# Four buffers of four key tiles for turned probabilities, in place of three buffers of six

## The chip, the core and the metric

The kernel runs on one core of one Trainium2 chip. A core has a matrix engine (TensorE, PE in the profile; PEld is its weight load), VectorE (DVE), ScalarE (ACT), GpSimd (POOL) and SyncE (SP), which run their own instruction streams and wait for each other by semaphores. The metric is the device time of one execution in microseconds (us), lower is better. Before the change the median of three runs is 974.43 us (974.11 to 976.95).

## The reference

One transformer block on 2048 tokens of 128 channels. What is computed, cut to its core:

```python
latent_kv = x @ w_kv_down                      # 2048 x 128
k, v = split(latent_kv @ w_kv_up)              # 16 heads of 64
q = x @ w_q                                    # 16 heads of 64
att = softmax(causal(q @ k.T * 64 ** -0.5))    # 2048 x 2048 for each head
x = layernorm(x + (att @ v) @ w_out)
gate, y = fp4(x) @ fp4(w_gate).T, fp4(x) @ fp4(w_up).T   # 352 wide
x = layernorm(x + fp4(silu(gate) * y) @ fp4(w_down).T)
```

`fp4` rounds blocks of 16 numbers to a grid of eight magnitudes and scales them back.

## The kernel before, in words

The 16 heads are worked on as eight pairs (p = 0 to 7). The two heads of a pair lie in the two halves of the partitions. The 2048 queries are cut into 16 tiles of 128, and two tiles form a group (g = 0 to 7). Group g needs 2g + 2 key tiles of 128 keys, because of the causal mask. Per pair and group the steps are:

- **S** (`scores`, L880, matmuls L889 and, for the mask, L894 and L897): one query tile against a chunk of up to 512 keys, both heads, into two PSUM banks. DVE takes the row maximum of each bank (`chunk_max`, L716), then ACT takes the exponential of each bank (`exp_chunk`, L616) and frees it.
- When all chunks of a group are done, DVE works out row factors (L723 to L745) and POOL scales the probabilities in place (`scale_rows`, L565).
- **T** (`turn`, L901, L914): transposes of the probabilities of up to two key tiles, into two banks. A bank is copied to a buffer `turned` by DVE (L709) or ACT (L602), the other bank by either of the two.
- **M** (`times_values`, L919, L933): the turned probabilities of one run of key tiles times the values, added up in the bank `y_ps`.
- **O** (`project_out`, L939, L947): the group's result, copied out by ACT (L659), times the output weights, into one bank; DVE adds it to the residual (L817).
- **P** and **V** (L866, L876): projections to queries and keys, and to values, once per pair.

In the last pair each finished group goes on into the normalisation and the feed-forward part (L990 to L1015 on PE, L759 to L778, L836 and L844 on DVE), which runs on after the attention has ended.

A group's key tiles are cut into runs by `runs(g)`: a run is what one M step takes, and one run fills one `turned` buffer.

```python
def runs(g):
    out, j, n = [], 0, GT * g + GT
    while j < n:
        m = min(MAX_RUN, n - j)
        if n - j - m == 2 and m == MAX_RUN:
            m -= 2
```

With `MAX_RUN = 6` the runs of the groups 0 to 7 are 2; 4; 6; 4+4; 6+4; 6+6; 6+4+4; 6+6+4 tiles. That is 15 M steps per pair. The buffers rotate: run n writes buffer n modulo `BUFFERS`, and its T steps wait for the M step of run n - `BUFFERS` (`run_before`, L161).

Seven PSUM banks form a ring (`RING = 7`). S, T, P and V take the next two banks of the ring, O the next one. A step that wants a bank waits on PE until the reader of the bank's use seven places before has finished (`wait_free`, L448). `y_ps` is outside the ring.

No order of instructions is written by hand. `lay_out` (L245) is a list scheduler that runs when the kernel is built: every step has a cost in ns, an engine, what it must come after, and a rank; the scheduler puts the steps in a row per engine, and may put a copy on ACT or on DVE. It charges `CHANGE = 140` ns where PE changes between its three ways of cutting the array ("half": S and T, which use half the rows; "column": M, O, P and V, which use half the columns; "full"). All engines then run their rows strictly in that order. So `BUFFERS` and `MAX_RUN` do not only set sizes: they change the whole order on all four engines.

Of the kernel before, what the change touches and what calls it, by code (L numbers as in the profile page):

```python
# [24 lines left out]
GQ = GT * P  # L25
BANK = 512
RING = 7
BUFFERS = 3
FF = 352
BLK = 16  # L30
FFK = [(0, 128), (128, 128), (256, 96)]
# [12 lines left out]
SEQUENCE = [(p, g) for p in range(PAIRS) for g in ORDERS_OF_PAIRS[p]]  # L44
PLACE = {pg: n for n, pg in enumerate(SEQUENCE)}
PROJECTIONS = [("q", 0), ("k", 0), ("q", 1), ("k", 1)]
MAX_RUN = 6

BUFFER = {0: 0, 1: 1, 2: 0, 3: 1, 4: 2, 5: 3, 6: 2, 7: 3}

# [10 lines left out]
# [7 lines that stand above are left out]
# [93 lines left out]
def run_before(key):  # L161

    n = RUN_NUMBER[key] - BUFFERS
    return RUN_KEYS[n] if n >= 0 else None
# [163 lines left out]
def block_kernel(nc, x, w_kv_down, w_kv_up, w_q, w_out, w_gate, w_up, w_down, out):  # L328
# [3 lines left out]
    with ExitStack() as ctx:  # L332
        def sb(name, shape, dt=F32):
            return ctx.enter_context(nc.sbuf_tensor(name, shape, dt))
# [15 lines left out]
        for g in (2, 3, 6, 7):  # L350
            probs_of[g] = probs_of[g - 2]
        turned = [sb(f"turned{k}", [P, MAX_RUN * 2 * GQ]) for k in range(BUFFERS)]
        yT = [sb(f"yT{k}", [P, GQ]) for k in range(2)]
# [114 lines left out]
        def turned_of(p, g, k):  # L468
            return turned[RUN_NUMBER[(p, g, k)] % BUFFERS]

# [600 lines left out]
```

## Time and profile before

| | before |
|---|---|
| median of three runs | 974.43 us |
| the profiled execution | 976.93 us |
| its span (first to last instruction) | 975.1 us |
| PE busy | 875.3 us, 90% |
| DVE busy | 715.3 us, 73% |
| ACT busy | 664.8 us, 68% |
| POOL busy | 428.8 us, 44% |
| TensorE clock granted, mean | 0.96 of full speed |
| one pair of heads (pairs 1 to 6) | 104.0 us each |

The span starts at 0. The first pair's scores begin at 38.6 us, pair 1 begins at 126.3 us, each of the pairs 1 to 6 takes 104.0 us, pair 7 begins at 748.0 us, the last row maximum ends at 879.2 us, and the last M of the attention ends at 904.4 us. Then the rest of the feed-forward part follows to 975.1 us. Busy time of PE is modelled, since matmuls are pipelined, so waits are best read from the starts of two steps that follow each other. Every f32 matmul of S, M, O, P and V stands twice in the trace, the transposes of T once: an M step of six key tiles is x24, one of four x16.

### The profile page before, as it was taken

What the parts mean: (1) busy time and instruction counts of PE and PEld (TensorE: products, weight loads), DVE (VectorE), ACT (ScalarE), POOL (GpSimd) and SP (SyncE); (2) the same over time, 40 slices, a digit from 0 to 9 for tenths busy, and PEclk for the clock granted to TensorE, in tenths of its full rate; (3) what the DMA queues carried; (4) which work ended last, traced back from release to release, by engine and by line L of the source; (5) the groups of instructions that cost most, each with busy time, mean ns of one, the idle gap of its engine ahead of it and who ended that gap; (6) DMA issues with size and microseconds to landing.
All of it is one profiled execution on the core that took longest, in us unless ns stands there. A gap on an engine that the chain in (4) does not pass through costs nothing.

```text
span 975.1 us, 25144 instructions
## 1 busy us (share of the span) xinstructions
PE 875.3 (90%) x9993; PEld 551.9 (57%) x9993; DVE 715.3 (73%) x1589; ACT 664.8 (68%) x1858; POOL 428.8 (44%) x704
## 2 busy tenths in 40 slices
PE   6679999999999999999999999999999988889663
PEld 2446556655655566555665566556664745557443
DVE  1577777787787777886688777876777599878774
ACT  4477766776677766875688667776777588786432
POOL 0064263456345544435343634563454309727131
PEclk9789999999999999999999999999999999999865
DMA  3000000000000000000000000000000000000000
GB/s 86 4 2 1 2 7 7 1 2 7 1 8 1 5 3 7 2 2 7 8 2 2 7 7 3 1 7 3 7 2 2 3 4 2 1 7 7 6 17 11
DMA packets 10115, 6.46 MB, mean 7 GB/s; under 512 B 784, under 2 KB 10000, under 8 KB 10000
## 3 DMA queue, kind: packets, MB, share of 16 engines
q1 hardware_dynamic: 9088, 4.31, 1.6%
q8 instruction: 81, 1.33, 0.6%
q10 hardware_dynamic: 912, 0.54, 0.2%
q14 instruction: 34, 0.28, 0.1%
HBM read 3.75 MB, written 1.05 MB: 5 GB/s over the span
## 4 chain that ended last, share of the span: by engine, by line
PE 76%; DVE 10%; POOL 5%; ACT 4%; issue 3%; DMA 1%; SPq 0%; ACTq 0%; POOLq 0%; DVEq 0%
PE y_ps L933 23%; PE bank L889 22%; PE bank L914 14%; PE bank L866 6%; POOL probs L565 4%; DVE negmax L716 4%; PE bank L876 3%; PE bank L947 3%; ACT probs L616 2%; DVE turned L709 2%; PE bank L1015 1%; PE bank L997 1%; POOL x_lat L578 1%; DVE ffn L778 1%; DMA resid<-in_L_attn_x_dram 1%
## 5 line engine op out<-in xcount | busy, mean ns | idle before, releaser
L565 POOL TENSOR_SCALAR probs<-probs,scales 128x512 f32<-128x512 f32 (+3 forms) x640 | 392.6, 636 | 436.3 <-DVE scales L745 417.1
L616 ACT ACTIVATE probs<-bank,negmax 128x512 f32<-128x512 f32 (+3 forms) x640 | 392.8, 630 | 32.6 <-DVE negmax L716 27.3
L716 DVE TENSOR_REDUCE negmax<-bank 128x1 f32<-128x512 f32 (+3 forms) x640 | 353.1, 602 | 60.0 <-PE bank L897 38.2
L889 PE MATMUL bank<-kT,qT 64*128 64x512 f32 (+3 forms) x1280 | 308.6, 564 | 13.3 <-ACT probs L616 7.8
L933 PE MATMUL y_ps<-turned,v 128*64 128x256 f32 (+1 forms) x2304 | 256.2, 371 | 1.9 <-DVE turned L709 1.3
L709 DVE COPY turned<-bank 128x512 f32<-128x512 f32 (+1 forms) x288 | 185.0, 655 | 70.8 <-PE bank L914 69.7
L914 PEld LDWEIGHTS bank<-ident,probs 64*128 64x128 f32 x4352 | 168.8, 142 | 112.4 <-issue 99.8
L602 ACT COPY turned<-bank 128x512 f32<-128x512 f32 (+1 forms) x288 | 157.6, 564 | 100.3 <-PE bank L914 98.1
L914 PE MATMUL bank<-ident,probs 64*128 64x64 f32 x4352 | 191.9, 230 | 32.1 <-issue 20.4
L933 PEld LDWEIGHTS y_ps<-turned,v 128*64 128x64 f32 x2304 | 158.9, 137 | 100.9 <-issue 31.2
L616 ACT ACTIVATION_READ_ACCUMULATOR probs<-bank,negmax 128x1 f32 x640 | 134.5, 210 | 0.0
L889 PEld LDWEIGHTS bank<-kT,qT 64*128 64x128 f32 x1280 | 104.2, 191 | 43.0 <-issue 27.3
L659 ACT COPY yT<-y_ps 128x256 f32<-128x256 f32 x64 | 24.1, 377 | 44.2 <-PE y_ps L933 43.5
L947 PEld LDWEIGHTS bank<-w_op,yT 128*64 128x64 f32 x512 | 28.1, 137 | 34.3 <-issue 29.4
L947 PE MATMUL bank<-w_op,yT 128*64 128x128 f32 x512 | 41.8, 284 | 0.2
L709 DVE COPY v<-bank 128x512 f32<-128x512 f32 x16 | 11.1, 692 | 29.6 <-PE bank L876 29.6
L876 PE MATMUL bank<-w_vp,x_lat 128*64 128x128 f32 x512 | 31.3, 283 | 0.0
L876 PEld LDWEIGHTS bank<-w_vp,x_lat 128*64 128x64 f32 x512 | 30.1, 144 | 0.4 <-issue 0.4
L866 PE MATMUL bank<-x_lat,w_kp 128*64 128x512 f32 x128 | 30.2, 592 | 0.0
L866 PE MATMUL bank<-x_lat,w_qp 128*64 128x512 f32 x128 | 30.2, 592 | 0.0
L1005 PE MATMUL bank<-ident,x_lat 128*128 128x128 f32 (+1 forms) x48 | 10.1, 360 | 21.6 <-POOL x_lat L578 21.2
L570 POOL TENSOR_TENSOR rstd<-veps,neg_half 128x2 f32<-128x2 f32 x16 | 11.9, 743 | 38.3 <-DVE veps L793 38.3
(96 smaller groups left out, 534.7 us busy)
## 6 DMA issues: line engine op xcount, KB each, us to landing
resid<-in_L_attn_x_dram SPq DMA_DIRECT2D x2, 512.0 KB, 5.2
out_dram<-ffn SPq DMA_DIRECT2D x8, 128.0 KB, 1.8
w_qp<-in_L_attn_w_q_dram SPq DMA_DIRECT2D x8, 64.0 KB, 2.0
w_kp<-in_L_attn_w_kv_up_dram SPq DMA_DIRECT2D x8, 64.0 KB, 2.1
w_vp<-in_L_attn_w_kv_up_dram SPq DMA_DIRECT2D x8, 64.0 KB, 2.0
w_op<-in_L_attn_w_out_dram SPq DMA_DIRECT2D x8, 64.0 KB, 1.9
probs<-in_L_ffn_w_down_dram ACTq DMA_DIRECT2D x1, 176.0 KB, 5.7
probs<-in_L_ffn_w_gate_dram ACTq DMA_DIRECT2D x1, 128.0 KB, 3.9
```

Source lines behind the costliest of these rows:

```text
L565: pool.tensor_scalar(row, row, scales[:, g, t, h, c:c + 1], 1.0, ALU.mult, ALU.mult).then_inc(rows_scaled, 1)
L602: return act.copy(to, frm)
L616: act.activation(probs_of[g][:, t, h, a:a + m], banks[bank_of(use, h)][:, 0:m], ACT.Exp, bias=negmax[:, g, t, h, c:c + 1], scale=1.0, accu ...
L659: act.copy(yT[b][:, :], y_ps[:, 0:GQ]).then_inc(y_copied, 1)
L709: return dve.tensor_copy(to, frm)
L716: dve.tensor_reduce(negmax[:, g, t, h, c:c + 1], banks[bank_of(use, h)][:, 0:m], AX.X, ALU.max, negate=True).then_inc(max_ready, 1)
L866: ins = pe.matmul(banks[to[k]][cols, :], lhs[:, cols], rhs[:, a:a + BANK], start=True, stop=True)
L876: ins = pe.matmul(banks[bank_of(it, t // 4)][a:a + HEAD, (t % 4) * P:(t % 4 + 1) * P], latT[:, j * P + a:j * P + a + HEAD], w_vp[:, :], st ...
L889: ins = pe.matmul(into[h][:, 0:m], qT[rows, i * P:(i + 1) * P], kT[rows, a:a + m], start=True, stop=not end)
L914: ins = pe.transpose(banks[bank_of(it, half)][:, at:at + HEAD], probs_of[g][rows, t, h, j * P:(j + 1) * P], ident[rows, rows])
L933: ins = pe.matmul(y_ps[h * HEAD:(h + 1) * HEAD, lo:GQ], v[:, j, h * HEAD:(h + 1) * HEAD], turned_of(p, g, k)[:, a:a + GQ - lo], start=(j = ...
L947: ins = pe.matmul(banks[bank_of(it)][a:a + HEAD, t * P:(t + 1) * P], yT[place % 2][:, t * P + a:t * P + a + HEAD], w_op[:, :], start=True, ...
```

## The change

Two constants. A buffer holds four key tiles where it held six, and there are four of them where there were three, so the buffers hold 16 tiles in all where they held 18. The runs of the groups 0 to 7 become 2; 4; 2+4; 4+4; 4+2+4; 4+4+4; 4+4+2+4; 4+4+4+4 tiles, which is 20 M steps per pair instead of 15. The matmuls, transposes, copies and exponentials are the same in number and shape.

```diff
-BUFFERS = 3
+BUFFERS = 4
...
-MAX_RUN = 6
+MAX_RUN = 4
```

What moves is the order. The rows below are PE's, word for word: line, operation, output and inputs, shape, count.

PE at the start of a pair (pairs 2 to 6), behind the projections: L914 is T of the pair before (32 rows are two T steps), L889 with 512, 128 or 256 columns is S of this pair, L933 is M (x12 is six key tiles). Before:

```order
L914 MATMUL bank<-ident,probs 128x64 x32
L889 MATMUL bank<-kT,qT 128x512 x2
L914 MATMUL bank<-ident,probs 128x64 x16
L889 MATMUL bank<-kT,qT 128x512 x2
L914 MATMUL bank<-ident,probs 128x64 x16
L889 MATMUL bank<-kT,qT 128x128 x2
L894 MATMUL bank<-tables_b 128x64 x2
L897 MATMUL bank<-tables_b 128x64 x2
L933 MATMUL y_ps<-turned,v 64x256 x12
```

and now:

```order
L914 MATMUL bank<-ident,probs 128x64 x32
L889 MATMUL bank<-kT,qT 128x512 x2
L914 MATMUL bank<-ident,probs 128x64 x16
L889 MATMUL bank<-kT,qT 128x512 x2
L933 MATMUL y_ps<-turned,v 64x256 x8
L914 MATMUL bank<-ident,probs 128x64 x16
L889 MATMUL bank<-kT,qT 128x128 x2
L894 MATMUL bank<-tables_b 128x64 x2
L897 MATMUL bank<-tables_b 128x64 x2
L914 MATMUL bank<-ident,probs 128x64 x16
L889 MATMUL bank<-kT,qT 128x512 x2
L933 MATMUL y_ps<-turned,v 64x256 x8
```

The first M step, of six tiles, stood behind four T and three S steps. It is now of four tiles and stands behind three T and two S steps, and the next one of four follows after two T and two S steps more.

PE near the end of a pair, where the transposes of groups 6 and 2 alternate with the last scores of groups 7 and 3. Before:

```order
L914 MATMUL bank<-ident,probs 128x64 x16
L889 MATMUL bank<-kT,qT 128x512 x2
L933 MATMUL y_ps<-turned,v 64x256 x8
L914 MATMUL bank<-ident,probs 128x64 x12
L889 MATMUL bank<-kT,qT 128x512 x2
L914 MATMUL bank<-ident,probs 128x64 x16
L889 MATMUL bank<-kT,qT 128x512 x2
L933 MATMUL y_ps<-turned,v 64x256 x6
L933 MATMUL y_ps<-turned,v 64x128 x2
L914 MATMUL bank<-ident,probs 128x64 x16
L889 MATMUL bank<-kT,qT 128x512 x2
```

and now:

```order
L933 MATMUL y_ps<-turned,v 64x256 x12
L914 MATMUL bank<-ident,probs 128x64 x16
L889 MATMUL bank<-kT,qT 128x512 x2
L914 MATMUL bank<-ident,probs 128x64 x12
L889 MATMUL bank<-kT,qT 128x512 x2
L914 MATMUL bank<-ident,probs 128x64 x16
L889 MATMUL bank<-kT,qT 128x512 x2
L894 MATMUL bank<-tables_b 128x64 x2
L897 MATMUL bank<-tables_b 128x64 x2
L914 MATMUL bank<-ident,probs 128x64 x16
L889 MATMUL bank<-kT,qT 128x512 x2
L933 MATMUL y_ps<-turned,v 64x256 x6
```

Two M steps of four tiles with two T and two S steps between them have become one M of six tiles (two runs of four and two together), four T and four S steps in a row, and an M step of four.

PE in pair 7, after the values' projection: L947 is O. Before, a part of a run of 14 S steps:

```order
L947 MATMUL bank<-w_op,yT 64x128 x4
L889 MATMUL bank<-kT,qT 128x512 x2
L889 MATMUL bank<-kT,qT 128x128 x2
L894 MATMUL bank<-tables_b 128x64 x2
L897 MATMUL bank<-tables_b 128x64 x2
L889 MATMUL bank<-kT,qT 128x512 x2
L889 MATMUL bank<-kT,qT 128x256 x2
L894 MATMUL bank<-tables_b 128x64 x2
L897 MATMUL bank<-tables_b 128x64 x2
L889 MATMUL bank<-kT,qT 128x512 x4
L889 MATMUL bank<-kT,qT 128x384 x2
L894 MATMUL bank<-tables_b 128x64 x2
```

and now, at the same scores (group 5):

```order
L889 MATMUL bank<-kT,qT 128x512 x2
L914 MATMUL bank<-ident,probs 128x64 x16
L889 MATMUL bank<-kT,qT 128x512 x2
L914 MATMUL bank<-ident,probs 128x64 x16
L889 MATMUL bank<-kT,qT 128x512 x2
L894 MATMUL bank<-tables_b 128x64 x2
L897 MATMUL bank<-tables_b 128x64 x2
L933 MATMUL y_ps<-turned,v 64x256 x6
L933 MATMUL y_ps<-turned,v 64x128 x2
L947 MATMUL bank<-w_op,yT 64x128 x4
L914 MATMUL bank<-ident,probs 128x64 x16
L947 MATMUL bank<-w_op,yT 64x128 x4
```

The scores of groups 2, 5 and 3 stood in one row ahead of the first transposes of group 4; they now alternate with those transposes, with M and with O.

In all, a pair of the pairs 2 to 6 has 98 stretches of one kind of step on PE where it had 95, and 34 changes between "half" and "column" where it had 32. DVE takes 294 of the copies to `turned` and ACT 282, where both took 288.

## Rows read from the trace of the kernel before

**Rows 1.** The page, part 1: busy us, share of the span, instructions.
```profile
PE 875.3 (90%) x9993; PEld 551.9 (57%) x9993; DVE 715.3 (73%) x1589; ACT 664.8 (68%) x1858; POOL 428.8 (44%) x704
```

**Rows 2.** Busy time by stretch: pair 3. Stretch, length, busy by engine, clock, DMA.
```profile
334.35:438.34 103.99, 99.99 (x1218) 61.93 (x1216) 78.64 (x170) 75.28 (x216) 48.43 (x82) 1.00 0.02 4
```

**Rows 3.** Timeline of PE, start of pair 3: start us, us, instruction, idle before.
```profile
340.47 1.08 PE L889 MATMUL bank<-kT,qT 64*128 64x512 f32 x4
341.39 0.66 PE L914 MATMUL bank<-ident,probs 64*128 64x64 f32 x16
341.88 1.08 PE L889 MATMUL bank<-kT,qT 64*128 64x512 f32 x4
343.45 0.71 PE L914 MATMUL bank<-ident,probs 64*128 64x64 f32 x16 [0.49 <-issue]
344.07 0.49 PE L889 MATMUL bank<-kT,qT 64*128 64x128 f32 x4
```

**Rows 4.** Timeline of all engines around the wait that ends at 343.42.
```profile
342.57 0.69 ACT L616 ACTIVATE probs<-bank,negmax 128x512 f32<-128x512 f32 x1
342.81 0.68 DVE L709 COPY turned<-bank 128x512 f32<-128x512 f32 x1
343.15 0.20 ACT L616 ACTIVATION_READ_ACCUMULATOR probs<-bank,negmax 128x1 f32 x1
343.24 0.69 ACT L616 ACTIVATE probs<-bank,negmax 128x512 f32<-128x512 f32 x1
...
343.42 0.60 PEld L914 LDWEIGHTS bank<-ident,probs 64*128 64x128 f32 x16 [1.29 <-issue]
```

**Rows 5.** Timeline of PE, later in pair 3: two other kinds of wait.
```profile
389.03 0.66 PE L947 MATMUL bank<-w_op,yT 128*64 128x128 f32 x8
390.25 0.71 PE L914 MATMUL bank<-ident,probs 64*128 64x64 f32 x16 [0.57 <-issue]
...
409.80 0.69 PE L914 MATMUL bank<-ident,probs 64*128 64x64 f32 x16
410.96 1.13 PE L889 MATMUL bank<-kT,qT 64*128 64x512 f32 x4 [0.48 <-DVE turned L709]
```

**Rows 6.** Timeline of PE in pair 3: an M of six tiles and one of four.
```profile
393.73 1.10 PE L889 MATMUL bank<-kT,qT 64*128 64x512 f32 x4
394.76 2.81 PE L933 MATMUL y_ps<-turned,v 128*64 128x256 f32 x24
397.50 0.59 PE L914 MATMUL bank<-ident,probs 64*128 64x64 f32 x12
...
420.17 1.95 PE L933 MATMUL y_ps<-turned,v 128*64 128x256 f32 x16
422.04 0.59 PE L914 MATMUL bank<-ident,probs 64*128 64x64 f32 x12
```

**Rows 7.** The page, part 5: all M steps: busy, mean ns, idle before them.
```profile
L933 PE MATMUL y_ps<-turned,v 128*64 128x256 f32 (+1 forms) x2304 | 256.2, 371 | 1.9 <-DVE turned L709 1.3
```

**Rows 8.** Busy time by stretch, pair 7.
```profile
748.00:790.00 42.00, 40.98 (x546) 27.68 (x544) 25.17 (x57) 21.90 (x60) 16.91 (x29) 1.00 0.01 3
790.00:809.00 19.00, 14.81 (x90) 6.36 (x87) 18.79 (x44) 19.00 (x64) 2.89 (x5) 1.00 0.00 1
```

**Rows 9.** Timeline of PE: first S of the run of 14, and the T behind it.
```profile
790.79 1.13 PE L889 MATMUL bank<-kT,qT 64*128 64x512 f32 x4 [0.43 <-ACT probs L616]
...
808.95 1.22 PE L914 MATMUL bank<-ident,probs 64*128 64x64 f32 x32 [1.84 <-POOL probs L565]
```

**Rows 10.** Groups of DVE by form, 878 to 975 us: busy, mean ns, idle before.
```profile
L778 DVE SCALAR_TENSOR_TENSOR ffn<-ffn 128x704 f32<-128x704 f32 x6 | 5.7, 950 | 0.1
L709 DVE COPY turned<-bank 128x512 f32<-128x512 f32 x9 | 5.7, 679 | 0.9 <-PE bank L914 0.9
L836 DVE TENSOR_TENSOR x_lat<-bank,x_lat 128x352 f32<-128x352 f32 x10 | 5.2, 517 | 2.0 <-ACT x_lat L672 1.9
```

## The prediction

> **What bounds the kernel now.** I read the busy times first. PE is busy for 90% of the span, DVE for 73%, ACT for 68%, POOL for 44% [rows 1]. The shares by stretch say more. In a middle pair PE is busy for 99.99 of 103.99 us at the full clock, 2.4 GHz, while DVE has 78.6 and ACT 75.3 [rows 2]. So for six pairs, 624 of 975 us, PE's own row of work sets the time, and only two things can shorten it: less time per step, or fewer waits between steps. The third view is the timeline of PE in one pair, read by the starts of neighbouring steps, because a busy PE hides part of a wait. An S step of 512 columns followed by a T takes 0.92 us and a T followed by an S 0.49 us (340.47 to 341.39 to 341.88). The same S step followed by a T that is late takes 1.57 us, and the late T itself 0.62 us (341.88 to 343.45 to 344.07) [rows 3]. That is 0.65 + 0.13 = 0.78 us lost.
>
> What ends that wait is seen on the other engines. The first exponential of the S step of 340.47 starts at 342.57 and its accumulator read ends at 343.35; the T's weight load starts at 343.42 [rows 4]. So the T waits for a PSUM bank of the ring, which the exponential frees 2.95 us after its S began. The second exponential starts 0.67 us later. A strict alternation T, S, T, S, T asks for that bank again 0.91 + 0.49 + 0.92 = 2.32 us after the S began, and is 0.6 us too early each time. Once an M step stands in the alternation, which takes no bank of the ring, the wait is covered. Behind an O, which takes one bank, the next step wants both banks of the older S: O to T takes 1.22 us (389.03 to 390.25) where about 0.52 would do [rows 5].
>
> **The ledger of one pair before.** Read through the whole of pair 3 like this, PE loses: three times the alternation wait, 0.78, 0.78 and 0.7 us; three times the wait behind an O, 0.70, 0.45 and 0.68; once 0.64 for a T behind a short S that follows such a wait; once 0.67 for an S that waits for a copy (409.80 to 410.96 where 0.49 would do [rows 5]); once 0.2 at an M behind an O. Sum 5.6 us of 104.0. Nine places, the first [rows 3], two more [rows 5], the others of the same kinds.
>
> **The change part by part.** (1) The work itself: the same matmuls, transposes, copies and exponentials, so 0. Six copies in all move from ACT to DVE; at 0.68 us each [rows 4] on engines that have over 25 us free in a middle pair [rows 2], 0.
>
> (2) More visits to M. Per pair the order has 34 changes of the array's cut instead of 32, one visit more. Its price, from rows: an S of 512 followed by M takes 1.03 us (393.73 to 394.76) instead of 0.92, 0.11 more. An M of 24 takes 2.74 us (394.76 to 397.50) and one of 16 takes 1.87 (420.17 to 422.04) [rows 6], so 8 matmuls cost 0.87 and the fixed part is 1.87 - 2 x 0.87 = 0.13 to 0.14. Together 0.25 us, and I take 0.3, since the T behind the M changes the cut back; all of it is exposed, as PE is the bound: +0.3 us per pair. The Trainium skill, TensorEngine Tiling (Array Packing), Key Properties, says that changing the tiling mode drains TensorE, which speaks against this change; the sum agrees in sign, 0.3 us for each visit. By that rule alone the six pairs would be 1.8 us slower and nothing else would happen; I weigh that below as a rival.
>
> (3) Where the waits go. I walked the new order of one pair with the rule that rows 4 give: first exponential 2.95 us after its S, the next 0.67 us on. The start of the pair alternates two T and two S with M steps of four tiles, about 1.9 us each, so the first two alternation waits (1.56) go. The third (0.7) goes too, since an M of six tiles now stands behind the second S. Two of the three O steps with a wait are now followed by M instead of T or S: 0.70 and 0.68 go, with the 0.64 and the 0.2 beside them. The copy wait and the O wait in front of group 6's second transposes stay: 1.1. New ones come where the order leaves four T and four S in a row. Near the end of the pair the third T wants its bank at 2.9 us of the stretch and gets it at 3.5: 0.6 + 0.13, with the later ones just in time, 0.75. In the stretch behind group 4, with two short steps in it, the same walk gives 0.4. For what such a walk doesn't see (copies that queue behind maxima, other short steps) I put 0.85. Sum after 3.1 us, so 5.6 - 3.1 = 2.5 us less waiting per pair. Bounds: if every wait went and none came, -5.6; if each wait only moved, 0. I take 2.5, nearer to the middle, because the kinds are read from rows and only the allowance is free.
>
> (4) Buffers. Total depth falls from 18 to 16 tiles, and short runs of two tiles occupy a buffer of four. T steps wait for the M four runs back. In the new order the M steps follow their T steps so closely that I see no T whose M is not several steps past; I put 0 for it, bound above by one T wait of 0.8 us per pair. The other side is that an M comes sooner after its last copies. A copy on DVE ends at 343.49 for a T that began at 341.39 [rows 3, 4], 2.1 us. The shortest distance that I find in the new pair is a T, then S, T, S, then M, about 2 us with short S steps; cost 0 to 0.3, in the allowance.
>
> Per middle pair: -2.5 + 0.3 = -2.2 us. Six pairs: -13.2 us (range -30 to +2).
>
> (5) Pair 0 has the same kinds of wait behind its opening scores and gets the same treatment: -2 us (0 to -4). The opening row of 16 S steps is unchanged.
>
> (6) Pair 7 and the end. Here PE isn't the bound: DVE is idle for 17 of 42 us between 748 and 790, and between 790 and 809 ACT is busy for all of 19.00 us and DVE for 18.79 while PE waits [rows 8]. The run of 14 S steps lasts from 790.79 to 808.95, 18.2 us [rows 9], where 14 S steps by the prices above are 11.7 us: 6.5 us of PE time lost. The new order puts T, M and O between these scores, and five S steps ahead of the values' projection, in the stretch where DVE and ACT were idle. Most of the 6.5 us can be saved, and 1.84 us of waiting for POOL at 808.95; I take 7. Against it stands the end: behind the last row maximum the new DVE row holds more feed-forward work: one large chain of quantising begun one step earlier, two L778, one L776, two L836 and one L844 more, and three copies, one L817 and one group's statistics fewer. At 0.95, 0.52 and 0.68 us [rows 10] and their like that is about 6.7 - 3.7 = +3 us on an engine that is nearly full there. Net -4 us (-10 to +6).
>
> Sum: -13.2 - 2 - 4 = -19.2 us. The profiled execution is 976.93 us with a span of 975.1, so 957.7 by its own time. The median of the three runs is 2.5 us below the profiled one, and against it the sum is 955.2. I predict 956.5 us.
>
> **The rivals.** *Waits move, nothing is gained in the middle* (chance 0.09): the ring has seven banks and ACT and DVE the same rates before and after; the 0.3 us visits are then all that the middle pairs feel, +1.8 us, pair 0 gives 0 and the end -4: 974.7 by the profiled execution, about 973 us against the median. For it: two stretches of four T and four S are new. Against it: the ledger's O waits go by their neighbour alone. This is also what the tiling rule leaves.
>
> *M waits for its own copies* (chance 0.06, slower): runs of four give M less distance from its last T. A copy ends 2.1 us after its T began, and T and one S give 1.4 us, so an M placed that close would wait 0.7 us. Before, such waits are 1.3 us in the whole trace [rows 7]. It decides once four of the roughly sixteen M visits of a pair wait so, 2.8 us; with seven it is 4.9 - 2.2 = +2.7 us per pair and 16 over six, with the end at -4 and pair 0 at 0: about 987 us.
>
> *Much more is gained* (0.15): the new order leaves nearly no wait, -4.5 us per pair, -27, with -3 and -8: about 938 us.
>
> *The end spoils it* (0.10): the middle pairs gain 13 but pair 7, whose waits come from POOL and from the feed-forward steps that PE meets in a fixed order, loses 6: 967 us.
>
> *The fourth buffer is what pays.* The Trainium skill, Perfetto Trace Analysis, Optimization Strategy, takes equal gaps that repeat for a sign of too few buffers. By the rows the repeating gap ends with an exponential, so the short resource is the bank ring, which isn't changed; the time would be that of the forecast, only the cause another, so it has no chance of its own.
>
> **How the numbers follow.** The forecast has 0.60, the four rivals with times of their own 0.40. The range holds the forecast's bounds and the mishap at the end, and leaves out most of the two outer cases: 944 to 971 us. What this kernel's measurement can tell from no change is about 0.3%, 3 us. Faster by more than that: the forecast, the large gain, the spoilt end and a little of the first rival, 0.87. Within: 0.06. Slower: 0.07.
>
> **What would show it.** In the changed profile a middle pair should last about 101.8 us. PE's starts should show no late T behind the first three S steps of a pair, an O followed at once by M, and one late T of about 0.7 us in the long alternation near the pair's end. M's own idle time should stay near 2 us in all [rows 7]. The last maximum should end some 20 us earlier than 879 us, and the stretch from there to the end should be about 3 us longer than its 96 us. I am wrong if a middle pair is above 103.5 us, or if the gaps on PE end with copies to `turned`.

## The result and the profile after

The changed kernel takes 942.7 us (median of four, 941.1 to 943.7). The kernel before takes 975.0 us in the same comparison. The ratio is 0.966, with a 95% interval of 0.964 to 0.969. So the change gains 32 us. I had forecast 956.5 us with a range of 944 to 971, so the time is just below the range and the forecast gain of 19 us was too small.

The page of the changed kernel, part 1 and the row of all M steps, which answer to [rows 1] and [rows 7]:

```profile
PE 864.5 (92%) x9993; PEld 543.2 (58%) x9993; DVE 710.8 (76%) x1595; ACT 655.3 (70%) x1848; POOL 425.5 (45%) x704
...
L933 PE MATMUL y_ps<-turned,v 128*64 128x256 f32 (+1 forms) x2304 | 263.5, 374 | 1.9 <-DVE turned L709 1.4
```

PE has the same 9993 matmuls, and M still waits 1.9 us in all: the M steps, which come sooner after their copies, did not get late.

Where the time went is read from the starts of the pairs. Each row below is a difference of starts in the profiled executions.

| stretch | before | after | change | predicted |
|---|---|---|---|---|
| start to pair 1 | 124.0 | 123.0 | -1.0 | -2 |
| pairs 1 to 6 | 624.0 | 608.1 | -15.9 | -13.2 |
| pair 7 to the last row maximum (about 848.5 after) | 131.2 | 117.4 | -13.8 | -7 |
| last row maximum to the end | 95.9 | 90.8 | -5.1 | +3 |
| span | 975.1 | 939.3 | -35.8 | -19.2 |

The spans differ by 35.8 us and the medians by 32.3: the profiled execution of the kernel before is the longest of its four (976.95 us), that of the changed kernel the shortest (941.11 us). The middle pairs repeat to 0.1 us in every trace of one order, so up to 3.5 us of the change outside them, most likely in pair 7 and the end, can be the choice of the execution. Pair 1 starts at 124.0 us before; the 126.3 us given above lies 2.3 us further on, among its projections.

(In pair 1's start there is a scatter of a few us between kernels that do the same up to there: it lies between 121.1 and 125.8 us in the runs below. So only differences within a trace are used for what follows.)

Busy time by stretch in the changed kernel: a middle pair, pair 7 up to the last row maximum, and from there to the end. Columns as in [rows 2] and [rows 8].

```profile
326.33:427.52 101.19, 99.38 (x1220) 61.53 (x1218) 78.33 (x172) 74.75 (x215) 48.32 (x81) 1.00 0.02 5
731.10:848.50 117.40, 111.75 (x1276) 70.56 (x1274) 97.00 (x239) 86.86 (x243) 62.55 (x103) 0.99 0.01 2
848.50:939.30 90.80, 59.27 (x474) 43.50 (x472) 69.72 (x178) 42.03 (x104) 35.59 (x49) 0.84 0.04 13
```

And the same three in the kernel before:

```profile
332.02:436.02 104.00, 100.00 (x1221) 61.94 (x1218) 78.66 (x170) 75.30 (x216) 48.44 (x81) 1.00 0.02 4
748.00:879.17 131.17, 116.67 (x1262) 74.67 (x1258) 103.89 (x238) 96.54 (x259) 63.14 (x98) 0.96 0.01 3
879.17:975.10 95.93, 60.30 (x488) 44.95 (x487) 65.99 (x177) 38.55 (x92) 34.24 (x49) 0.77 0.04 11
```

DVE is the third busy number. From pair 7 to the end it works 103.89 + 65.99 = 169.9 us before and 97.00 + 69.72 = 166.7 us after. So it idles 57.2 us before and 41.5 us after: 15.7 of the 18.9 us that this stretch gained are less idle time of DVE. PE has the same 1748 matmuls there and is the fuller of the two, before and after:

```profile
748.00:975.10 227.10, 176.96 (x1748) 119.62 (x1744) 169.88 (x415) 135.10 (x350) 97.38 (x147) 0.88 0.02 6
731.10:939.30 208.20, 171.02 (x1748) 114.06 (x1744) 166.72 (x416) 128.89 (x346) 98.14 (x152) 0.92 0.02 7
```

PE idles 50.1 us before and 37.2 after, and its busy time for the same matmuls falls by 6.0 us, with a mean granted clock of 0.92 instead of 0.88. Only behind the last row maximum is DVE the fuller one (65.99 against 60.30 us before). So neither engine bounds this stretch alone. Between 790 and 809 us, where the kernel before had its row of 14 S steps and 14.81 us of PE work [rows 8], the changed kernel has:

```profile
790.00:809.00 19.00, 16.96 (x226) 11.15 (x224) 18.59 (x51) 17.27 (x51) 13.09 (x23) 1.00 0.01 2
```

The start of a middle pair, PE's timeline, answers to [rows 3]:

```profile
334.79 1.08 PE L889 MATMUL bank<-kT,qT 64*128 64x512 f32 x4
335.70 0.66 PE L914 MATMUL bank<-ident,probs 64*128 64x64 f32 x16
336.20 1.08 PE L889 MATMUL bank<-kT,qT 64*128 64x512 f32 x4
337.20 1.95 PE L933 MATMUL y_ps<-turned,v 128*64 128x256 f32 x16
339.08 0.71 PE L914 MATMUL bank<-ident,probs 64*128 64x64 f32 x16
339.63 0.44 PE L889 MATMUL bank<-kT,qT 64*128 64x128 f32 x4
```

The second S step at 336.20 is followed by an M of four key tiles instead of a T. The T at 339.08 comes 2.88 us after that S, and has no idle time before it. M to T takes 1.88 us, S to M 1.00 us, the prices of [rows 6].

Near the end of the pair, in the new row of four T and four S steps, the wait is back. PE, ACT and the weight load (PEld), answering to [rows 4]:

```profile
413.79 1.07 PE L889 MATMUL bank<-kT,qT 64*128 64x512 f32 x4
414.70 0.53 PE L914 MATMUL bank<-ident,probs 64*128 64x64 f32 x12
415.07 1.08 PE L889 MATMUL bank<-kT,qT 64*128 64x512 f32 x4
...
415.65 0.69 ACT L616 ACTIVATE probs<-bank,negmax 128x512 f32<-128x512 f32 x1
416.24 0.20 ACT L616 ACTIVATION_READ_ACCUMULATOR probs<-bank,negmax 128x1 f32 x1
...
416.51 0.60 PEld L914 LDWEIGHTS bank<-ident,probs 64*128 64x128 f32 x16 [1.19 <-issue]
416.54 0.71 PE L914 MATMUL bank<-ident,probs 64*128 64x64 f32 x16 [0.39 <-issue]
```

S to T is 1.47 us instead of 0.92. The accumulator read of the first exponential of the S of 413.79 ends at 416.44, and the weight load follows at 416.51: the same chain as in the kernel before.

Adding up, per kind of step, the time from its start to the start of the next step on PE shows a middle pair as a balance (us, with the number of stretches of each kind):

| | S | T | M | O | P and V | sum |
|---|---|---|---|---|---|---|
| before | 37.4 (36) | 19.1 (35) | 31.0 (13) | 6.0 (8) | 10.5 | 104.0 |
| after | 35.4 (36) | 18.8 (35) | 31.9 (16) | 4.6 (8) | 10.5 | 101.2 |
| runs of two, below | 35.6 (35) | 19.3 (34) | 32.8 (20) | 4.7 (8) | 10.5 | 102.9 |

S steps lose 2.0 us of waits behind them, O steps 1.4 and T steps 0.3; M pays 0.9 for three stretches more, 0.5 of it a wait behind the short M of group 0.

### The profile page after: what moved, and what is told of

It is laid out like the page before. It is cut to its first block, busy times and chain, and to the rows that moved or that the text cites. A ratio compares the mean times of both kernels' runs of the same rounds, so it can differ in the third digit from the quotient of the medians.

```text
span 939.3 us, 25140 instructions
## 1 busy us (share of the span) xinstructions
PE 864.5 (92%) x9993; PEld 543.2 (58%) x9993; DVE 710.8 (76%) x1595; ACT 655.3 (70%) x1848; POOL 425.5 (45%) x704
## 3 DMA queue, kind: packets, MB, share of 16 engines
HBM read 3.75 MB, written 1.05 MB: 5 GB/s over the span
## 4 chain that ended last, share of the span: by engine, by line
PE 80%; DVE 10%; ACT 5%; issue 3%; POOL 2%; DMA 1%; SPq 0%; ACTq 0%; POOLq 0%; DVEq 0%
PE y_ps L933 24%; PE bank L889 24%; PE bank L914 15%; PE bank L866 6%; PE bank L947 3%; PE bank L876 3%; ACT probs L616 3%; DVE negmax L716 2%; DVE turned L709 1%; PE bank L1015 1%; DMA resid<-in_L_attn_x_dram 1%; DVE amax L759 1%; PE bank L1005 1%; ACT turned L602 1%; DVE x_lat L836 0%
## 5 line engine op out<-in xcount | busy, mean ns | idle before, releaser
L889 PE MATMUL bank<-kT,qT 64*128 64x512 f32 (+3 forms) x1280 | 303.9, 558 | 5.6 <-ACT probs L616 3.8
L933 PE MATMUL y_ps<-turned,v 128*64 128x256 f32 (+1 forms) x2304 | 263.5, 374 | 1.9 <-DVE turned L709 1.4
L914 PEld LDWEIGHTS bank<-ident,probs 64*128 64x128 f32 x4352 | 166.0, 140 | 111.0 <-issue 93.7
L933 PEld LDWEIGHTS y_ps<-turned,v 128*64 128x64 f32 x2304 | 160.1, 138 | 103.6 <-issue 38.2
L914 PE MATMUL bank<-ident,probs 64*128 64x64 f32 x4352 | 189.3, 227 | 20.4 <-issue 14.3
L889 PEld LDWEIGHTS bank<-kT,qT 64*128 64x128 f32 x1280 | 101.1, 189 | 27.5 <-issue 17.2
L947 PEld LDWEIGHTS bank<-w_op,yT 128*64 128x64 f32 x512 | 27.7, 136 | 26.5 <-issue 25.0
L947 PE MATMUL bank<-w_op,yT 128*64 128x128 f32 x512 | 41.3, 282 | 0.2 <-issue 0.2
L817 DVE TENSOR_TENSOR resid<-bank,resid 128x256 f32<-128x256 f32 x64 | 26.3, 412 | 0.0
```

Of the source, the lines that this page charges most:

```text
L817: dve.tensor_tensor(dst, banks[bank_of(use)][:, 0:GQ], dst, ALU.add).then_inc(bank_free[bank_of(use)], 1)
L889: ins = pe.matmul(into[h][:, 0:m], qT[rows, i * P:(i + 1) * P], kT[rows, a:a + m], start=True, stop=not end)
L914: ins = pe.transpose(banks[bank_of(it, half)][:, at:at + HEAD], probs_of[g][rows, t, h, j * P:(j + 1) * P], ident[rows, rows])
L933: ins = pe.matmul(y_ps[h * HEAD:(h + 1) * HEAD, lo:GQ], v[:, j, h * HEAD:(h + 1) * HEAD], turned_of(p, g, k)[:, a:a + GQ - lo], start=(j = ...
L947: ins = pe.matmul(banks[bank_of(it)][a:a + HEAD, t * P:(t + 1) * P], yT[place % 2][:, t * P + a:t * P + a + HEAD], w_op[:, :], start=True, ...
```

## Experiments: run length and number of buffers

Two theories stood after the result. R: the run length sets the order, and the number of buffers does nothing in the middle pairs. B: the fourth buffer is what pays.

**run4_buf3**, run length alone:

```diff
-MAX_RUN = 6
+MAX_RUN = 4
```

> Runs of four key tiles with three buffers, the run size alone. Theory R (the run size sets the order, the number of buffers does nothing in pairs 1 to 6): PE's order is the changed kernel's up to pair 6, so a middle pair lasts 101.2 us and pair 7 begins at 731 us, as after; only pair 7 can differ. Time 943 to 952 us. Theory B (the fourth buffer is what pays): T steps wait for buffers, a middle pair is back at 103 to 104 us and the time is 958 to 970 us.

Measured: 959.0 us, ratio 0.984 (0.982 to 0.987). A middle pair, and pair 7 in two parts:

```profile
427.20:528.30 101.10, 99.29 (x1220) 61.43 (x1216) 78.26 (x171) 74.65 (x215) 48.24 (x81) 1.00 0.02 5
...
730.70:851.80 121.10, 111.19 (x1250) 69.71 (x1248) 97.46 (x231) 88.72 (x243) 63.20 (x101) 0.97 0.01 2
851.80:955.60 103.80, 65.31 (x500) 47.63 (x496) 73.72 (x190) 41.66 (x103) 35.73 (x51) 0.79 0.04 11
```

The middle is that of the changed kernel, with three buffers. Pair 7 up to the last maximum is 10 us shorter than before, but from there to the end it takes 103.8 us instead of 95.9. Together 224.9 us, where before has 227.1 and after 208.2. The total missed theory R's 943 to 952, since pair 7 came out worse than I had allowed. It lies in theory B's 958 to 970, but B wanted a middle pair of 103 to 104 us, and it is 101.1.

**run6_buf2**, two buffers of six:

```diff
-BUFFERS = 3
+BUFFERS = 2
```

> Runs of six with two buffers instead of three. Theory R: a middle pair stays at 104.0 us within 0.2, since its order is the one before; only pair 0 and pair 7 have another order. Time 970 to 985 us. Theory B (buffers are short): taking one of three away costs more than the fourth gave, a middle pair is over 106 us and the time over 990 us.

Measured: 967.5 us, ratio 0.992 (0.990 to 0.994): *faster* than with three buffers, and below the 970 to 985 that theory R allowed. Its middle pair, and pair 7 to the end:

```profile
437.50:541.50 104.00, 100.00 (x1221) 61.94 (x1219) 78.63 (x170) 75.30 (x216) 48.44 (x81) 1.00 0.02 4
...
749.50:966.40 216.90, 173.06 (x1748) 115.32 (x1744) 165.19 (x412) 134.44 (x353) 95.20 (x147) 0.91 0.02 6
```

So the middle pairs don't know how many buffers there are. Read in the code, this has a plain reason. No instruction waits for a buffer. A T step stands behind the M step of an older run on the same engine, and the number of buffers enters only the scheduler's list of what must come after what. In the middle pairs (2 to 6) that rule never binds: PE's order there is the same with two and three buffers of six, and with three, four and five of four. In pair 7 it changes which step is chosen next: with one buffer fewer, pair 7 and the end take 216.9 us where the kernel before takes 227.1.

**run4_early** has runs of four in pairs 0 to 6 and of six in pair 7; **run4_late** the reverse, with `[6] * LAST + [4]`. Both have three buffers of six.

```diff
-MAX_RUN = 6
+RUN_OF_PAIR = [4] * LAST + [6]
+MAX_RUN = max(RUN_OF_PAIR)
...
+def runs(p, g):
...
+    out, j, n, most = [], 0, GT * g + GT, RUN_OF_PAIR[p]
...
+        m = min(most, n - j)
```

> Runs of four in pairs 0 to 6, runs of six in pair 7, three buffers of six. Theory R1 (the 19 us of pair 7 and the end come from the runs of four in pair 7 itself): pair 7 begins at about 731 us, the stretch from there to the end is near the 227 us of before, 956 to 962 us in all. Theory R2 (pair 7 gains because of how pair 6's work is left over for it, or by another chance of the order): that stretch is near 208 us and the time near 943 us.

> Runs of six in pairs 0 to 6, runs of four in pair 7, three buffers of six. Theory R1: a middle pair lasts 104.0 us, pair 7 begins at 748 us and takes about 208 to 214 us with the end, 956 to 963 us in all. Theory R2: pair 7 and the end stay near 227 us and the time near 975 us.

Measured: run4_early 959.0 us (0.984, 0.981 to 0.987), with a middle pair of 101.2 and 226.2 us from pair 7 to the end. run4_late 975.5 us (1.000, 0.999 to 1.001), with a middle pair of 104.0 and 226.4 us from pair 7 to the end. So the 16 us of the middle pairs are the run length's alone. run4_early came out as R1 said, but run4_late came out as R2 said, and R1, that runs of four in pair 7 give the rest, fell: with three buffers, runs of four there take 226.4 us (run4_late) and 224.9 (run4_buf3), runs of six 226.2 (run4_early) and 227.1 (before).

**run4_buf5**, five buffers of four:

```diff
-BUFFERS = 4
+BUFFERS = 5
...
-        tables = sb("tables", [HEAD, TABLES])
+        ffn = sb("ffn", [P, 4480])
+        tables = ffn[0:HEAD, 0:TABLES]
...
-        w_d = sb("w_d", [C, C])
-        w_qp = sb("w_qp", [C, P])
+        w_d = ffn[:, TABLES:TABLES + C]
+        w_qp = ffn[:, TABLES + C:TABLES + C + P]
```

> Runs of four, five buffers; to make room two small tables and two weights lie in the feed-forward part's scratch. A middle pair 101.2 us, pair 7 begins at 731 us. Theory B7 (pair 7 needs buffers, and each further one helps): at or below the 942 us of four buffers. Theory O (no instruction ever waits for a buffer, so their number only moves the scheduler's choices in pair 7, and the end falls where it falls): the middle as with four, the stretch from pair 7 to the end anywhere from 205 to 226 us, so 940 to 960 us.

Measured: 954.8 us, ratio 0.977 (0.976 to 0.979), 220.3 us from pair 7 to the end. Three, four and five buffers give 224.9, 208.2 and 220.3 us there. That isn't a need for buffers; theory B7 fell and theory O stands.

**run2_buf8**, runs of two key tiles:

```diff
-BUFFERS = 4
+BUFFERS = 8
...
-MAX_RUN = 4
+MAX_RUN = 2
...
-        if n - j - m == 2 and m == MAX_RUN:
+        if n - j - m == 2 and m == MAX_RUN > 2:
```

> Runs of two key tiles, eight buffers: 36 M steps per pair and 38 changes of the array's cut where runs of four have 34. Theory V (a visit costs 0.3 us, and the covered waits are nearly used up at runs of four): 2 visits more cost 0.6 us, waits fall by at most 1.5, a middle pair lasts 100.3 to 101.8 us. Theory S (the shorter the run, the better the cover): under 100 us. Theory C (changes of cut cost more than 0.3 us when dense): over 102 us. Total 935 to 960 us with an open end in pair 7.

Measured: 964.0 us, ratio 0.987 (0.985 to 0.989), middle pair 102.9 us:

```profile
430.04:532.96 102.92, 100.60 (x1216) 62.83 (x1217) 78.47 (x171) 74.88 (x216) 48.47 (x81) 1.00 0.02 4
```

By the expectation this is theory C. The balance above shows where: S and O have nothing left to give (35.6 and 4.7 against 35.4 and 4.6), while M and T take 0.9 and 0.5 us more, with two more visits to the column cut. Four key tiles is the best of these three lengths for the middle pairs, and my price of 0.3 us for a visit doesn't cover what the denser order costs: 1.7 us with two more. What part of that is the change of cut and what part other small steps was not separated.

## Experiments: is it the bank ring?

The ledger in the prediction said that the waits are for banks of the ring. These two take one of the seven banks away:

```diff
-RING = 7
+RING = 6
```

> The kernel before with a ring of six banks instead of seven, the order planned for it. Theory K (the waits of a middle pair are for banks of the ring): S and T reach back only three steps, so there are more waits; a middle pair goes from 104.0 to 107 us or more. Theory N (they are not): 104 to 105 us, since the work is the same.

> The changed kernel with a ring of six banks. Theory K: a middle pair goes from 101.2 to 104 us or more, and still is below the one with runs of six, since an M step between the S and T steps covers waits for banks however many there are. Theory N: 101 to 102 us.

Measured: ring6_before 1002.8 us (ratio to before 1.028, 1.026 to 1.029), ring6_after 976.3 us (1.002, 1.000 to 1.004). A middle pair of ring6_before:

```profile
575.30:685.60 110.30, 100.46 (x1222) 64.07 (x1220) 80.55 (x170) 74.75 (x214) 48.35 (x80) 1.00 0.02 4
```

and of ring6_after, whose pairs alternate between two orders:

```profile
541.10:645.50 104.40, 100.93 (x1240) 62.74 (x1236) 80.22 (x171) 77.89 (x222) 54.30 (x89) 1.00 0.02 4
645.50:752.20 106.70, 99.77 (x1206) 63.11 (x1202) 76.82 (x165) 74.65 (x213) 42.73 (x73) 1.00 0.02 4
```

The pair goes from 104.0 to 110.3 us with runs of six (+6.3), and from 101.2 to 105.6 on average with runs of four (+4.4). The scheduler planned both orders anew, so ring and order changed together. But ring6_before has fewer changes of the array's cut (30 a pair, against 32), and its pair is longer in the steps that take two banks: S and T together 63.9 us against 56.5 by the balance, M 30.9 against 31.0. Theory K holds: banks are what the middle pairs are short of. That runs of four suffer less fits with more M steps, which take no bank, between the steps that do; it was not tested apart.

## Experiments: pair 7 and the end

**no_ff_before** and **no_ff_after** leave out the whole feed-forward part and both layer norms. Pair 7 is then attention alone.

```diff
 def feed_forward_steps(steps):
+    return
...
-                sp.wait_ge(normed[1], x + 1)
-                sp.dma_start(out_t[:, g * GT:(g + 1) * GT, :], res[x % 2]).then_inc(stored[x % 2], 16)
+                wait_read(sp, ("O", LAST, g))
+                sp.dma_start(out_t[:, g * GT:(g + 1) * GT, :], resid[:, g * GT:(g + 1) * GT, :]).then_inc(stored[x % 2], 16)
```

> Runs of six, three buffers, with the whole feed-forward part and both layer norms left out (the residual after the attention is stored). Its pair 7 is only attention. Theory A (the attention of pair 7 gains from runs of four by itself, over 10 us): pair 7 from its start to the last row maximum is over 10 us longer here than in the same kernel with runs of four. Theory D (the attention alone gains what a middle pair gains, and the rest of the 19 us is how the feed-forward steps fit between): the two differ by 2 to 5 us. Time about 860 us.

> Runs of four, four buffers, with the whole feed-forward part and both layer norms left out. Pairs 1 to 6 last 101.2 us as in the changed kernel. Theory A: 30 us below the same kernel with runs of six. Theory D: 17 for the pairs before, 2 to 5 for pair 7, so 19 to 22 us below it, about 840 us.

Measured: 879.1 and 860.8 us, 18 us apart. Pair 7 of no_ff_before, up to the last row maximum and from there on:

```profile
745.36:853.60 108.24, 100.50 (x1215) 63.55 (x1213) 78.00 (x170) 74.17 (x215) 49.81 (x83) 1.00 0.03 8
853.60:876.80 23.20, 19.75 (x312) 15.86 (x308) 9.16 (x21) 7.74 (x19) 10.50 (x16) 1.00 0.06 18
```

and of no_ff_after:

```profile
730.43:835.30 104.87, 100.33 (x1232) 63.68 (x1230) 78.85 (x173) 74.21 (x214) 53.27 (x88) 1.00 0.03 9
835.30:857.80 22.50, 19.09 (x296) 14.42 (x292) 8.65 (x21) 7.32 (x18) 10.48 (x16) 0.99 0.07 19
```

131.4 against 127.4 us, 4 us apart. Theory D: the attention of pair 7 gains about what a middle pair gains, and a little more. The total times were forecast as about 860 and 840 us, each some 20 us too low; the 18 us between them are just under theory D's 19 to 22. The other 15 of the 18.9 us (11 to 15, given the choice of the executions) only exist where the feed-forward steps are put between.

**Four draws of the same kernels.** The scheduler's assumed costs of the quantising steps are scaled by 0.95 and 1.05 in both kernels. No instruction changes, pairs 0 to 6 keep their order, pair 7 gets another. The edit for 1.05:

```diff
+    big, small = [round(1.05 * d) for d in big], [round(1.05 * d) for d in small]
     for x, g in enumerate(LAST_ORDER):
```

> The changed kernel, with the scheduler's assumed cost of the quantising steps 5% lower. No instruction changes; the order is the same up to pair 6 and another in pair 7. Pair 7 begins at 731 us. Theory F (four buffers and runs of four give the short end by themselves): pair 7 to the end stays at 205 to 212 us, 938 to 946 us in all. Theory L (the length of that stretch hangs on small turns of the scheduler, and 208 us is a good draw): between 210 and 226 us, 944 to 960 us in all.

> The changed kernel, with the scheduler's assumed cost of the quantising steps 5% higher, no instruction changed. Theory F: 938 to 946 us. Theory L: 944 to 960 us, pair 7 to the end 210 to 226 us.

> The kernel before, with the scheduler's assumed cost of the quantising steps 5% lower, no instruction changed. Pair 7 begins at 748 us. Theory F: pair 7 to the end 224 to 229 us, 972 to 978 us in all. Theory L: anywhere from 208 to 228 us, so that at least one of the two variants of before is 4 us or more away from 975.

> The kernel before, with the scheduler's assumed cost of the quantising steps 5% higher, no instruction changed. Theory F: 972 to 978 us. Theory L: pair 7 to the end anywhere from 208 to 228 us.

| | time, us | pair 7 to the end, us | DVE busy there | DVE idle there |
|---|---|---|---|---|
| before | 975.0 | 227.1 | 169.9 | 57.2 |
| before_costs_down | 967.0 | 217.5 | 171.9 | 45.6 |
| before_costs_up | 971.7 | 223.2 | 171.6 | 51.6 |
| after | 942.7 | 208.2 | 166.7 | 41.5 |
| after_costs_down | 952.4 | 217.7 | 170.2 | 47.5 |
| after_costs_up | 954.3 | 221.4 | 170.4 | 51.1 |
| costs_20_down (below) | 949.1 | 215.2 | 170.4 | 44.8 |

Theory L holds, F falls. A 5% change in an assumed cost moves this stretch by 4 to 13 us. The stretches are those of the profiled executions, which lie up to 3 us from the medians. The kernel before sits at the long end of its draws and the changed kernel has the shortest stretch of the table. The mean time of the three draws with runs of six is 971.2 us, and of the four with runs of four and four buffers 949.6 us: 21.6 us apart, which is 16 us for the middle and the rest for pair 7. The number of buffers is a draw too: with run6_buf2 (967.5 us) on the one side and run4_buf3 and run4_buf5 (959.0 and 954.8) on the other, the means are 970.3 and 952.1 us, 18 us apart. So few draws give the mean gain to a few us only.

**Is it VectorE's work?** In the changed kernel DVE has 29 of pair 7's 72 copies, in after_costs_up 37. These runs keep the order and move eight copies:

```diff
+MOVED = [it for it in ORDERS["ACT"] if it[0] == "tcopy" and it[1] == LAST][-8:]
+for _it in MOVED:
+    ORDERS["ACT"].remove(_it)
+    ORDERS["DVE"].append(_it)
+ORDERS["DVE"].sort(key=lambda it: ENDS[it])
```

> The changed kernel with the last eight of ScalarE's copies to turned in pair 7 moved to VectorE (37 there, as in after_costs_up), every other instruction in its place. Theory W (VectorE's work is the bound of pair 7 and the end): 8 x 0.65 = 5 us longer, about 947 to 948 us. Theory I (the order and its waits make the difference, VectorE has room): 942 to 944 us.

> after_costs_up with the last eight of VectorE's copies to turned in pair 7 moved to ScalarE (29 on VectorE, as in the changed kernel), order otherwise kept. Theory W: 5 us off the 954, about 949 us. Theory I: 953 to 955 us.

> The changed kernel with the last eight of VectorE's copies in pair 7 moved to ScalarE (21 on VectorE). Theory W: 3 to 5 us shorter, 938 to 940 us, unless ScalarE becomes late. Theory I: 942 to 944 us, or longer where the copies queue behind exponentials.

> The changed kernel with the scheduler's assumed cost of the quantising steps 20% lower: another order of pair 7, no instruction changed. If that stretch is a draw from about 208 to 226 us, its middle is 218 and the time 945 to 956 us; below 941 us it would be the best draw so far.

Measured: after_8_to_dve 947.6 us (0.973, 0.971 to 0.974), about 5 us longer than the changed kernel, as theory W said. costs_up_8_to_act 956.5 us (0.981, 0.979 to 0.982), where W said 949: nothing gained. after_8_to_act 941.6 us (0.967, 0.965 to 0.969), the same as the changed kernel. costs_20_down 949.1 us (0.974, 0.972 to 0.976), within the expected draw. After the last maximum, after_8_to_dve:

```profile
847.80:946.10 98.30, 63.69 (x474) 46.16 (x470) 73.41 (x185) 38.13 (x96) 35.58 (x49) 0.81 0.04 12
```

and after_8_to_act:

```profile
847.80:938.50 90.70, 59.34 (x474) 43.49 (x470) 65.82 (x169) 45.49 (x112) 35.62 (x49) 0.84 0.04 13
```

With eight copies more, DVE works 3.7 us more than in the changed kernel and the stretch is 7.5 us longer in the profiled executions (4.9 us by the medians of the kernels). With eight fewer it works 3.9 us less and the stretch is as long as in the changed kernel. So in these runs work added to VectorE cost at least its own time, and work taken from it turned into idle time. Neither theory holds alone. That the chain of the last groups (their quantising steps, the POOL step behind each, PE's turn in its fixed row) sets the floor is a guess that no run tests. Which single step makes the changed kernel's order 10 us better than its neighbours was not found. It stays open.

One more cause was not tested: TensorE's granted clock. In the end stretch PE waits often and the clock goes between its two levels. The twelve matmuls of one group's down projection (L1015) in the changed kernel, at the full clock and at half (two of the 14 in the second row are the next step's):

```profile
886.91:888.50 1.59, 1.58 (x12) 1.39 (x12) 1.38 (x3) 0.00 (x0) 0.00 (x0) 1.00 0.02 4
913.13:916.04 2.91, 2.91 (x14) 2.91 (x14) 1.03 (x3) 0.88 (x1) 0.62 (x1) 0.50 0.00 0
```

From pair 7 to the end the mean granted clock is 0.92 in the changed kernel, 0.89 in after_costs_up and after_costs_down, and 0.88 in the kernel before, and the same 1748 matmuls keep PE busy for 171.0, 176.4, 175.9 and 177.0 us. So the longer orders also had slower matmuls, and some of the 4 to 13 us may be that. How much of it lies where others wait for PE wasn't separated.

## Why the prediction was wrong, step by step

- *What bounds the middle, and by what.* Right. The waits end with exponentials that free a bank of the ring, and taking a bank away lengthens the pair by 6.3 and 4.4 us.
- *The ledger of a middle pair.* I had 5.6 us of waits before and 3.1 after, plus 0.3 for a visit: -2.2. Measured -2.8 in the pairs 2 to 6 and -1.9 in pair 1, whose order differs: -15.9 us over the six against -13.2. The places came out as walked: no late T behind the first S steps, one of 0.55 us in the row of four near the end, and the wait behind the O of group 1 still there. I missed a wait of 0.5 us behind the short M of group 0, so the allowance and the visits together were about 1 us too high; which of the two was not separated.
- *More visits to M.* Right in sign. By the balance, M pays 0.9 us for three more stretches, the 0.5 us wait among it. The Trainium skill's rule that a change of the tiling mode drains TensorE (TensorEngine Tiling (Array Packing), Key Properties) would have made the six pairs slower if it were all that happened. The trace has them 15.9 us faster, so the covered waits outweigh it at runs of four. At runs of two, 102.9 us against 101.2, more visits cost more than they cover; no run shows how much of that is a drain.
- *Buffers cost nothing, and are not what pays in the middle.* Right in the middle pairs: 101.1 us with three, 101.2 with four. The Trainium skill's reading of equal gaps as a possible shortage of SBUF or PSUM (Perfetto Trace Analysis, Optimization Strategy) fits the trace in the bank ring (a PSUM bank fewer: +6.3 us a pair) and not in the buffers.
- *M does not wait for its own copies.* Right, 1.9 us in all.
- *Pair 0.* -1.0 against -2, within what the start-up scatters.
- *Pair 7 and the end.* This is the step that failed. I put -7 + 3 = -4 us, with bounds of -10 and +6. Measured -18.9; the last row maximum came 30 us earlier and not 20. The +3 had the wrong sign too: DVE did have 3.7 us more work behind the last maximum (69.7 against 66.0), but 8.9 us less idle time, which I had not looked at. I priced one order against another by the waits of PE, in a stretch where no engine is the bound alone and where 50 us of PE's idle time and 57 us of DVE's are spread over many small waits. What the runs show in its place: 4 us are the attention's own, and most of the other 15 are the difference between a poor and a good draw of the order. Kernels of equal work lie between 208 and 227 us there, and shifting one group of the scheduler's costs by 5% goes from one to another. Against the 227.1 us of this kernel before, the six orders with seven banks and runs of four in every pair measured 208.2 to 224.9, or -19 to -2. My lower bound of -10 was too near.

So the mean gain of the draws, 18 to 22 us, is near the 19.2 that I forecast, but the single kernel in question isn't the mean, and that nearness is in part luck: pair 7 was priced by a wrong reason. The rival *much more is gained*, with 938 us, came nearer in time, but it put 27 us into the middle pairs and 8 into pair 7, where the trace has 15.9 and 18.9. The range failed because it did not hold the scatter of an order made by a list scheduler. It was also narrower than its own terms: their bounds add up to -44 to +8 us, or about 931 to 983 us.

## What to carry to other kernels

- Where a ring of banks is short, put work that takes no bank between the steps that do, in pieces just long enough to cover the reader's latency: here 1.9 us of value products between two pairs of transpose and scores. Halving the piece again cost 1.7 us a pair here.
- A constant that feeds a scheduler has two effects, its own and a new draw of the order. To tell them apart, shift an assumed cost by a few per cent in both kernels and compare the means, of more draws than the three and four here; where the draws scatter by 10 us, keep the best of several.
- In a stretch where several engines are nearly full, don't price a new order by the waits of one engine. Give the term the scatter that kernels of equal work show.

## What the runs showed of the hardware that I had not expected

- The first exponential of an S step of 512 columns has its accumulator read done 2.88 us after the S began (340.47 to 343.35) in the kernel before, and 2.65 us (413.79 to 416.44) in the changed one; the T's weight load follows 0.07 us later in both. The maximum on VectorE starts 1.13 us after the S in both. What differs is the copy that ScalarE has in hand before the exponential, of 512 columns in the first pair of rows and 384 in the second:

```profile
341.60 1.29 DVE L716 TENSOR_REDUCE negmax<-bank 128x1 f32<-128x512 f32 x2
342.09 0.58 ACT L602 COPY turned<-bank 128x512 f32<-128x512 f32 x1 [0.82 <-PE bank L914]
...
414.92 1.29 DVE L716 TENSOR_REDUCE negmax<-bank 128x1 f32<-128x512 f32 x2 [0.23 <-PE bank L889]
415.28 0.48 ACT L602 COPY turned<-bank 128x384 f32<-128x384 f32 x1 [0.70 <-PE bank L914]
```

  The exponential starts 2.10 us after the S behind the longer copy and 1.86 us behind the shorter one. So the latency that the ring must cover isn't a constant of the step.
- From the last row maximum to the end the mean granted clock of TensorE is 0.77 of full speed in the kernel before and 0.84 in the changed one, and 0.79 and 0.81 in run4_buf3 and after_8_to_dve. At half the clock the down projection above takes 2.9 us instead of 1.6.
